# A state-space scan: the skip term on TensorE with D on a diagonal, y turned back one tile at a time, and half of the output projection placed among the last sums

**Profiler page.** How to read it: one execution, slowest core, us unless ns; L and a number is a source line. 1 busy time by engine, 2 the same in 40 slices (tenths; PEclk the granted TensorE clock), 3 DMA queues, 4 the chain that set the end, 5 groups by cost and what they waited for, 6 DMA issues and landing times. The chain is left out here.

```text
span 1806.8 us, 34129 instructions
## 1 busy us (share of the span) xinstructions
PE 1649.4 (91%) x11460; PEld 1379.4 (76%) x11460; DVE 1503.5 (83%) x1239; ACT 1364.0 (75%) x2382; POOL 1319.2 (73%) x601
## 2 busy tenths in 40 slices
PE   7978899999989999999999998999998969998897
PEld 3424888888878888888888887888887847776684
DVE  6575899999999999989999998999997445554367
ACT  3555999999889999989999997999995033332232
POOL 0053899999989999989999998999998002220633
PEclk9968999999999999999999999999998989997999
DMA  8741554444634444444444453444445173000563
GB/s 297 204 7 55 163 147 149 143 145 137 185 119 147 147 139 145 144 153 133 142 146 145 139 170 118 140 145 142 146 147 182 52 214 122 0 1 4 172 204 124
DMA packets 204331, 244.51 MB, mean 135 GB/s; under 512 B 80211, under 2 KB 166447, under 8 KB 203967
## 3 DMA queue, kind: packets, MB, share of 16 engines
q1 hardware_dynamic: 184735, 217.86, 39.4%
q10 hardware_dynamic: 16416, 16.78, 2.8%
q0 software_dynamic: 3072, 8.39, 1.5%
HBM read 199.46 MB, written 42.50 MB: 134 GB/s over the span
## 5 line engine op out<-in xcount | busy, mean ns | idle before, releaser
L937 POOL TENSOR_TENSOR prod<-x,C_all 128x1024 f32<-128x1024 f32 x496 | 1179.6, 2433 | 41.8 <-DVE x L849 40.1
L849 DVE TENSOR_TENSOR_SCAN x<-decay,inp 128x1024 f32<-128x1024 f32 x512 | 1140.3, 2271 | 19.2 <-PE inp L772 9.5
L745 ACT ACTIVATE inT<-duT,B_now 128x256 f32<-128x256 f32 x1536 | 640.0, 496 | 30.2 <-PE inp L772 22.9
L781 PE MATMUL yT<-ident,prod 128*128 128x128 f32 x4096 | 552.9, 278 | 43.8 <-POOL prod L937 6.0
L751 ACT ACTIVATE decay<-delta,rates_now 128x1024 f32<-128x1024 f32 x512 | 558.2, 1137 | 10.3 <-DVE x L849 10.3
L781 PEld LDWEIGHTS yT<-ident,prod 128*128 128x128 f32 x4096 | 451.1, 142 | 105.9 <-POOL prod L937 102.8
L767 PE MATMUL inp<-ident,inT 128*128 128x128 f32 x3072 | 430.9, 277 | 24.9 <-DVE x L849 15.1
L767 PEld LDWEIGHTS inp<-ident,inT 128*128 128x128 f32 x3072 | 344.1, 142 | 62.8 <-DVE x L849 32.6
L772 PE MATMUL inp<-B_diag,duT 128*128 128x128 f32 x2048 | 314.5, 276 | 0.5 <-DMA C_all<-C_dram 0.5
L772 PEld LDWEIGHTS inp<-B_diag,duT 128*128 128x128 f32 x2048 | 270.7, 193 | 0.9 <-DMA C_all<-C_dram 0.9
L1109 POOL TENSOR_TENSOR p<-p,den 128x1232 f32<-128x1232 f32 x16 | 36.0, 2248 | 119.7 <-DVE den L1073 119.7
(11 more groups left out here) (184 smaller groups left out, 1190.7 us busy)
## 6 DMA issues: line engine op xcount, KB each, us to landing
C_all<-C_dram SPq DMA_DIRECT2D x256, 512.0 KB, 3.8
B_diag<-diag_dram SPq DMA_DIRECT2D x256, 128.0 KB, 3.6
diag_dram<-duT ACTq DMA_DIRECT2D x2, 8192.0 KB, 26.0
xs_dram<-zero SPq DMA_DIRECT2D x2, 2944.0 KB, 17.3
eo_dram<-eo SPq DMA_DIRECT2D x46, 128.0 KB, 2.5
xs<-xs_dram SPq DMA_DIRECT2D x22, 256.0 KB, 3.5
sz_dram<-sz SPq DMA_DIRECT2D x8, 512.0 KB, 2.6
sz_q<-sz_dram SPq DMA_DIRECT2D x4, 1024.0 KB, 7.2
```

What stands on the lines that cost most here:

```text
L745: last = nc.scalar.activation(inT[n % N_T][:, c, :], chunks(quarter)[:, c, :], ACT.Identity, scale=B_now[s][:, c, col:col + 1])
L781: last = nc.tensor.matmul(yT[:, c, k * P:(k + 1) * P], prod[i % N_PROD][:, c * P:(c + 1) * P], mem["ident"][:], start=False, stop=False, i ...
L849: nc.vector.tensor_tensor_scan(state[i % N_STATE][:], decay[i % N_DECAY][:], inp[i % N_IN][:], 0.0, ALU.mult, ALU.add).then_inc(scan_done, 1)
L937: nc.gpsimd.tensor_tensor(prod[i % N_PROD][:], state[i % N_STATE][:], C_all[n % N_C][:], ALU.mult).then_inc(prod_done, 1)
```

**Timings so far.**

| | before |
|---|---|
| median of 3 runs (lowest, highest) | 1806.49 us (1803.44, 1807.25) |
| profiled execution, its own time | 1808.56 us |
| its span in the profile | 1806.8 us |
| PE, busy share of the span | 91% |
| DVE | 83% |
| ACT | 75% |
| POOL | 73% |
| the scan in the profile | about 185 to 1394 us |
| the rest of the scan stage | about 1394 to 1433 us |

**Task.**

```python
def step(h, inputs):
    d_t, B_t, C_t, u_t = inputs
    dA = jnp.exp(d_t[:, :, None] * A)
    h = h * dA + (d_t * u_t)[:, :, None] * B_t[:, None, :]
    y_t = jnp.einsum('bdn,bn->bd', h, C_t)
    return (h, y_t)
_, ys = jax.lax.scan(step, h0, seq)
y = jnp.transpose(ys, (1, 0, 2)) + u * D        # the skip term
y = y * jax.nn.silu(z)                          # the gate
out = y @ W_out
return residual + out
```

**Patch.** D is put on the diagonals of four 128x128 matrices before the scan, and u times such a diagonal is added into `yT` by 16 matmuls a quarter, one after each of the sums 12 to 27 of its first turn. The zero matmuls go; the first and the last sum carry the start and stop flags. The copy of `yT` comes after three scans of the next quarter in place of two. Block 0 of y is turned back before tile 8 and block 1 before tile 10, each into the buffer that the scan has just left, while the neighbour tile goes to the other buffer; the gate reads y from PSUM and there is no separate skip pass. At the end, pair 0 of W_out comes ahead of the last two sums, pair 1 behind them, and the two turns back of the last quarter stand between the pairs 1, 2 and 3; the order of the PSUM banks changes to suit.

```diff
+        skip_diag = sb("skip_diag", [P, MB, P])
+        in_banks = [[half.rearrange("p (s d) -> p s d", s=2) for half in (inp[i][:, 0:HALF], inp[i][:, HALF:L])] for i in range(N_IN)]
+        outs = in_banks[1] + [yT[:, 2 * j:2 * j + 2, :] for j in range(BB // 2)] + in_banks[0]
...
+        def bank(at, i):
+            flipped = at.opens and BACK <= i < BACK + QM
+            return inp[(i + flipped) % N_IN]
...
             def transposes(at, i):
...
-                pe.wait_ge(scan_done, at.tiles + i - N_IN + 1 + SCAN_FREE)
+                if at.opens and i in (BACK + 1, BACK + QM + 1):
+                    pe.wait_ge(y_gated, (at.quarter - 1) * QM + (i - BACK) // QM + 1)
+                elif at.opens and i in (BACK, BACK + QM):
+                    pe.wait_ge(scan_done, at.tiles + i + SCAN_FREE)
+                else:
+                    pe.wait_ge(scan_done, at.tiles + i - N_IN + 1 + SCAN_FREE)
...
-            def bound(start):
-                for j in range(BB // 2):
-                    last = nc.tensor.matmul(yT[:, 2 * j:2 * j + 2, :].rearrange("p c d -> p (c d)"), zeros[:], zeros[:, 0:1].broadcast_to([1, HALF]),
-                                            start=start, stop=not start)
-                return last
+            def add_skip(quarter, part):
+                c, k = divmod(part, QM)
+                b, half = divmod(quarter, QD)
+                m = half * QM + k
+                nc.tensor.matmul(yT[:, c, k * P:(k + 1) * P], mem["u"][:, b, m, c * P:(c + 1) * P], skip_diag[:, m, :], start=False, stop=False)
...
             def turn_of(at, first=False, last=False):
                 for i in range(TILES):
                     if at.quarter < QUARTERS - 1 or not last or i + AHEAD < TILES:
-                        if first and at.quarter and i + AHEAD == BACK:
-                            pe.wait_ge(scan_done, at.tiles + BACK + SCAN_FREE)
-                            back(at.quarter - 1)
-                        if first and at.quarter and 0 <= i + AHEAD - BACK < QM:
-                            pe.wait_ge(y_skip, (at.quarter - 1) * QM + i + AHEAD - BACK + 1)
+                        for k in range(QM):
+                            if first and at.quarter and i + AHEAD == BACK + k * QM:
+                                if k == 0:
+                                    pe.wait_ge(yT_taken, Y_HALVES * at.quarter)
+                                pe.wait_ge(scan_done, at.tiles + BACK + k * QM - 1 + SCAN_FREE)
+                                back(at.quarter - 1, k, k % N_IN)
                         transposes(at, i + AHEAD)
                     if first and i == 0:
                         reach(pe, yT_taken, Y_HALVES * at.quarter)
-                        bound(True)
-                    add_up(at, i)
-                if last:
-                    bound(False).then_inc(yT_full, 1)
+                    if last and at.quarter == QUARTERS - 1 and i == TILES - QM:
+                        pe.wait_ge(ld_w, 16)
+                        pe.wait_ge(scan_done, QUARTERS * NS * QM + SCAN_FREE)
+                        pe.wait_ge(y_gated, QD * QM)
+                        project(0)
+                    add_up(at, i, start=first and i == 0, stop=last and i == TILES - 1)
+                    if first and SKIP_AT <= i < SKIP_AT + QM * BB:
+                        if i == SKIP_AT and at.quarter == 0:
+                            pe.wait_ge(skip_set, 1)
+                        add_skip(at.quarter, i - SKIP_AT)
...
-            back(QUARTERS - 1)
-            for pair in range(TB // 2):
...
+            project(1)
+            pe.wait_ge(yT_taken, Y_HALVES * QUARTERS)
+            back(QUARTERS - 1, 0, 0)
+            project(2)
+            pe.wait_ge(y_gated, (QUARTERS - 1) * QM + 1)
+            back(QUARTERS - 1, 1, 0)
+            project(3)
+            pe.wait_ge(y_gated, QUARTERS * QM)
+            for pair in range(BB // 2, TB // 2):
+                project(pair)
...
-            def skipped(quarter):
...
-                    nc.vector.scalar_tensor_tensor(out=rows, in0=rows, scalar=skip[:, m:m + 1], in1=inp[k % N_IN][:], op0=ALU.mult, op1=ALU.add).then_inc(y_skip, 1)
-            def gated(quarter, k):
+            def gated(quarter, k, slot):
...
-                dve.wait_ge(y_skip, quarter * QM + k + 1)
-                nc.vector.tensor_tensor(rows, rows, sz[:, k, :], ALU.mult).then_inc(y_gated, 1)
+                dve.wait_ge(y_back, quarter * QM + k + 1)
+                nc.vector.tensor_tensor(rows, inp[slot][:], sz[:, k, :], ALU.mult).then_inc(y_gated, 1)
...
             def steps(at, first=False, last=False):
                 for i in range(TILES):
-                    if first and at.quarter and i == BACK:
-                        skipped(at.quarter - 1)
+                    if first and at.quarter and i in (BACK, BACK + QM):
+                        gated(at.quarter - 1, (i - BACK) // QM, (i - BACK) // QM % N_IN)
                     scan(at, i)
...
-                    if first and at.quarter and i == 1:
+                    if first and at.quarter and i == 2:
                         take(at.quarter - 1)
-                    if first and at.quarter and BACK < i <= BACK + QM:
-                        gated(at.quarter - 1, i - BACK - 1)
...
+            dve.wait_ge(ld_late, 16)
+            for m in range(MB):
+                last = nc.vector.tensor_scalar(skip_diag[:, m, :], mem["ident"][:], skip[:, m:m + 1], None, ALU.mult)
+            last.then_inc(skip_set, 1)
```

More of the change, by code:

```diff
@@ L606, in stage_scan @@
     BACK = 8
+    SKIP_AT = 12
     Y_HALVES = 2
@@ L618, in stage_scan @@
         skip = sb("skip", [P, MB])
-        zeros = sb("zeros", [1, P], BF16)
+        skip_diag = sb("skip_diag", [P, MB, P])
         w_out = sb("w_out", [P, MB, D])
@@ L633, in stage_scan @@
         yT = ctx.enter_context(nc.psum_tensor("yT", [P, BB, QM * P], F32))
-        outs = [bank.rearrange("p (s d) -> p s d", s=2) for i in range(N_IN) for bank in (inp[i][:, 0:HALF], inp[i][:, HALF:L])]
-        outs += [yT[:, 2 * j:2 * j + 2, :] for j in range(BB // 2)]
+        in_banks = [[half.rearrange("p (s d) -> p s d", s=2) for half in (inp[i][:, 0:HALF], inp[i][:, HALF:L])] for i in range(N_IN)]
+        outs = in_banks[1] + [yT[:, 2 * j:2 * j + 2, :] for j in range(BB // 2)] + in_banks[0]
         x_again = [decay[i][:].rearrange("p (n d) -> p n d", d=D) for i in range(N_DECAY)]
@@ L640, in stage_scan @@
         row_in = [sem(f"row_in{i}") for i in range(N_C)]
-        zeros_set, warmed = sem("zeros_set"), sem("warmed_exp")
+        skip_set, warmed = sem("skip_set"), sem("warmed_exp")
         cols_in = sem("cols_in")
@@ L648, in stage_scan @@
         summed = sem("summed")
-        yT_full, yT_taken, y_back = sem("yT_full"), sem("yT_taken"), sem("y_back")
+        yT_taken, y_back = sem("yT_taken"), sem("y_back")
         projected, added = sem("projected"), sem("added")
         stats_done, mean_done = sem("stats1_done"), sem("mean1_done")
-        y_skip, y_gated = sem("y_skip"), sem("y_gated")
+        y_gated = sem("y_gated")
         class Turn:
@@ L659, in __init__ @@
                 self.turns = quarter * TURNS + turn
+                self.opens = isinstance(turn, int) and turn == 0 and quarter > 0
                 self.ends = isinstance(turn, int) and turn == TURNS - 1
@@ L706, in loads @@
                         sp.dma_start(rates_now[to][:], mem["rates"][:, :, bass.ds(first, SUB)]).then_inc(cols_in, 16)
+            sp.dma_start(skip[:], io["skip"]).then_inc(ld_late, 16)
             for quarter in range(QUARTERS):
@@ L715, in _ @@
                 if quarter == 0:
-                    sp.dma_start(skip[:], io["skip"]).then_inc(ld_late, 16)
                     sp.dma_start(mem["cx"][:], io["ctx_1024"].rearrange("b j d -> j b d")).then_inc(ld_late, 16)
@@ L730, in _ @@
                 sp.dma_start(mem[to], io[name].rearrange("(k p) n -> p k n", p=P)).then_inc(ld_attention, 16)
+            sp.wait_ge(ld_late, 16 * 3)
             sp.wait_ge(ld_attention, 16 * 3)
@@ L757, in _ @@
             pe.sem_inc(summed, SUM_FREE)
-            pe.wait_ge(zeros_set, 1)
             def transposes(at, i):
@@ L764, in transposes @@
                     pe.wait_ge(inT_act, at.steps + n + 1)
-                pe.wait_ge(scan_done, at.tiles + i - N_IN + 1 + SCAN_FREE)
+                if at.opens and i in (BACK + 1, BACK + QM + 1):
[4 more added lines that the diff above has]
+                    pe.wait_ge(scan_done, at.tiles + i - N_IN + 1 + SCAN_FREE)
                 for c in range(ACT_CH):
-                    nc.tensor.transpose(inp[i % N_IN][:, c * P:(c + 1) * P], inT[n % N_T][:, c, k * P:(k + 1) * P], mem["ident"][:])
+                    nc.tensor.transpose(bank(at, i)[:, c * P:(c + 1) * P], inT[n % N_T][:, c, k * P:(k + 1) * P], mem["ident"][:])
                 if k == 0:
@@ L771, in transposes, with add_up @@
                 for c in range(ACT_CH, BB):
```

(43 more changed lines are left out.)

**Forecast.** The prediction took GpSimd's (POOL's) products to bound the scan. From 1806.5 us it took 13 us for three boundaries (4.3 us each) and 10 us at the end, giving 1783; it predicted 1784 us, 1776 to 1794 in 8 cases of 10.

**Effect.** The edit saved 1.6% of the run time.

| | before | after |
|---|---|---|
| median (lowest, highest), us | 1804.97 (1801.38, 1807.25) | 1776.2 (1774.93, 1778.89) |
| runs | 4 | 4 |
| profiled execution, its own time, us | 1808.56 | 1774.93 |
| its span in the profile, us | 1806.8 | 1773.1 |
| PE, DVE, ACT, POOL busy | 91, 83, 75, 73% | 92, 84, 77, 74% |

The ratio is 0.9841, with a 95% interval from 0.9821 to 0.9861: 28.8 us faster between the medians.

The account below looks back on a forecast made before the run.

Parts of the forecast that it names:

- GpSimd's products set the pace of the scan, and only their waits count: In the scan, POOL's products (1179.6 us busy) set the pace; only savings of its 41.8 us idle time count.
- The second wait comes of the skip passes, since VectorE has hardly any lead there: At the first quarter change, POOL's 3.58 us wait follows two skip passes, 2.47 us plus 1.27 us waiting for y.
- The first wait at a boundary goes away: At a quarter change, POOL's 2.23 us wait after the copy of the sums should go, with one more state in hand.
- The second wait shrinks to about 1.5 us: At a quarter change, POOL's 3.58 us wait falls to about 1.5 us; DVE gains only some 0.16 us a tile.
- The skip matmuls fit into TensorE's gaps: In the scan, the 64 skip matmuls fit in gaps of PE, which is not the limit.
- The end comes 10 us earlier, less if the lower clock persists: After the last sums, W_out ends near 1421 instead of 1430.6, 10 us earlier, less a little if the slower clock persists.
- The way to a slower kernel: PE's in-order gate waits make POOL wait about 10 us a boundary, pair 0 delays last sums: some 1815 us; slower 0.03.

**Why the prediction was right in its direction and too small in its size.**

The kernel took 1776.2 us where 1784 us had been forecast, at the very edge of the stated range of 1776 to 1794 us, and 28.8 us came off where 22.5 us had been expected. The main cause lies in two places, which together make 27.2 us of the profiles' difference. From GpSimd's first product to its last the scan takes 16.6 us less: 5.5 us off GpSimd's wait after the copy of the sums, 4.6 us off its wait after the gate passes, 5.5 us off its products, which no gate pass lengthens any more, and the rest off small waits. The copy now stands one scan later and without zero matmuls ahead of it; VectorE makes no skip passes, and its gate passes read one input from PSUM. With the skip passes put back and the gates on SBUF, the scan grew by 14.8 us, not by longer products but by gates that waited for them and 20.2 us of GpSimd's waits behind those gates; with the skip passes alone it grew by 4.8 us. And the end of the stage takes 10.6 us less, since two pairs of W_out run while TensorE would stand still: with all pairs behind the last sums and both turns back, it grew by 9.0 us.

Point by point:

- *GpSimd's products set the pace of the scan, and only their waits count.* The first half was right: inside the scan their idle time fell from 24.4 to 13.4 us. The second half was the step that failed. The forecast counted idle time alone, so it took the products' length as given, and said that VectorE's time as such is worth nothing. But the products themselves became 5.5 us shorter in sum (1179.6 to 1174.1 us). Before the change the two that ran beside the gate passes took 3.36 and 3.26 us where most others take 2.38 us, because that pass read u and the gate both from SBUF. With the gates alone put back on SBUF inputs, a gate took up to 4.21 us, GpSimd waited 3.36 us behind it, the scan took 5.2 us more than the same scan with gates on PSUM (1189.7 against 1184.5 us, neither with a wait after its copies), and the kernel took 1780.0 us, 3.8 us more than the change. The mean of 2433 ns in the row of the products hid this; the longest ones would have shown it. They would also have shown 16 more of 3.3 us, beside the products that VectorE makes itself, which the change left as they were.
- *The second wait comes of the skip passes, since VectorE has hardly any lead there.* The mechanism was right. The passes alone, 7.5 us in all and with the sums kept in PSUM, made the scan 4.8 us longer than in the change; with the gates on SBUF inputs behind them it was 9.9 us more. The same conflict cost 5.2 us of scan without the skip passes in front. I read this as a matter of how many states GpSimd still has in hand while a gate waits for products to end; no run varied that number alone.
- *The first wait at a boundary goes away.* Largely: it was 8.0 us over three boundaries (2.23, 2.22, and 2.22 with 1.34) and is 2.5 us (0.81 with 0.30, 1.36, and none). What stayed is a new wait: TensorE stands still for 2.3 us until the copy is made, the granted clock in the 14 us around it was 0.88 at the two boundaries where something stayed and 1.00 at the third, and at the first VectorE then waits 1.05 us for its input. In all traces with the later copy, the wait came at just the 7 of 18 boundaries where the clock fell. Why it falls after some of these pauses and not after others was not settled.
- *The second wait shrinks to about 1.5 us.* It shrank from 11.1 to 6.5 us over three boundaries, to 2.2 us at each, since a gate of 1.20 us and 0.36 us of waiting for the tile behind it are a little more than the lead. That lead was itself set too high: the forecast took 0.16 us a tile from the products' mean, but without the 22 long ones they take 2.39 us and a scan 2.27 us, 0.12 us a tile. The two waits together gave 10.1 us, and all of GpSimd's idle time in the scan 11 us, where 13 us had been forecast; the products' 5.5 us, which had not been forecast, more than made up for it.
- *The skip matmuls fit into TensorE's gaps.* Right: their 64 matmuls (128 in the trace, 24.7 us) stand between sums, and nearly all of GpSimd's idle time (29.8 of 31.0 us) still ends with a scan.
- *The end comes 10 us earlier, less if the lower clock persists.* The size was right, 10.6 us, and its parts are now known. The two pairs' own time is 6.9 us. The clock is 2.1 us: it had fallen where TensorE stood still 1.2 us of every 2.3 us among the last sums, and when all pairs stood behind and matmuls whose results are thrown away took the two pairs' places, it stayed at 1.00. In the six traces with matmuls in those places the end ran at 1.00, in the two without at 0.86 and 0.87. The other 1.6 us are the zero matmuls that stood ahead of the last copy; the last skip passes cost nothing. The forecast had feared that the lower clock might stay; the pairs in the gaps kept it up.
- *The way to a slower kernel*, new waits of TensorE that hold up the transposes by 10 us a boundary, did not happen: a tile behind a gate waits 0.36 us.

That conflict of the two engines is described by the Trainium skill, SBUF — State Buffer, section "SBUF: two separate sides": VectorE and GpSimd share a pair of SBUF ports; a VectorE operation with two SBUF inputs contends for it with a GpSimd operation that reads SBUF; whichever starts first holds it for the whole instruction, and the other waits. The traces agree: a product of 3.36 us beside a gate that reads SBUF twice, gates of 1.86 to 4.21 us behind products, and 1.20 us with 2.38 us where the gate reads PSUM. In the gate of 4.21 us they show something more: it was also passed by a product that began 0.75 us after it.

**What to carry to other kernels.**

Where two engines are both near their limit, look at the longest instances of an operation beside the other engine's work, not at the mean: a pass that reads both inputs from SBUF can stretch its neighbour's work or starve behind it, and here a PSUM input avoided both. When an engine that runs ahead by few buffers gets extra work at a boundary, the wait of the next engine is that work less the lead, so take passes away from it first. Work that is ready early is best put where TensorE would stand still at the end of a stage: here it took 6.9 us off the end and kept the clock up.

**What the runs showed of the hardware that was not expected.**

- A VectorE pass with two SBUF inputs did not get its turn between two GpSimd products that followed each other without a pause. It was issued at 499.45; one product ran from 497.88 to 500.26 and the next from 500.20 to 502.58, and the pass ended at 503.66, 1.08 us after the second. At the next boundary the same pass, issued at about the same distance from the end of a product, got in at once and took 1.86 us; what decides between the two was not settled. The scans, with one input in PSUM, ran beside the products all the time, 2272 ns each.
- The same conflict lengthened products in one kernel (two of 3.3 us a boundary, gates of 1.2 to 1.45 us) and gates in another (2.45 and 2.95 us, products of 2.38 us). In the changed kernel the gates on SBUF inputs cost 5.2 us of scan without skip passes ahead of them, and 9.9 us with them.
- After the same pause of 2.3 us of TensorE the granted clock fell to the lower level at 7 of 18 boundaries and held at 11, and kernels with the same scan differed in how many. Each fall came with 0.9 to 1.5 us of waiting of GpSimd: the same scan took 1184.5 us where the clock held at all three boundaries and 1187.5 us where it fell at two.
